# Graph attention with a residual layer norm: own orders for the first and last step, a one-instruction normalisation, and a reordered middle

**Profiler page.** One profiled execution on the slowest core, in us unless ns is written; L12 is line 12 of the kernel. 1 busy time (PEld: TensorE's weight loads), 2 busy tenths in 40 slices (PEclk: granted clock), 3 DMA queues, 4 the chain that ended last, 5 costly groups with the idle time before them and its releaser, 6 DMA issues.

```text
span 579.4 us, 9615 instructions
## 1 busy us (share of the span) xinstructions
PE 539.9 (93%) x2824; PEld 267.9 (46%) x2824; DVE 466.4 (81%) x830; ACT 506.8 (87%) x907; POOL 431.4 (74%) x219
## 2 busy tenths in 40 slices
PE   5486799999999999999999999999999999899883
PEld 2233354545454454545544454545454554444331
DVE  1485577998889888989889888988999888888384
ACT  3033699999999999999999999999999999999991
POOL 5400457698896979697997979697988979798924
PEclk9656799999999999999999999999999999999998
DMA  3995686359955997369945997289744995331011
GB/s 138 213 248 132 162 203 164 94 140 231 205 137 112 212 230 187 86 160 257 186 128 115 229 223 182 58 186 259 164 145 115 231 207 137 110 75 39 2 36 37
DMA packets 111491, 89.45 MB, mean 154 GB/s; under 512 B 75984, under 2 KB 93008, under 8 KB 111440
## 3 DMA queue, kind: packets, MB, share of 16 engines
q1 hardware_dynamic: 110576, 87.13, 63.0%
q0 software_dynamic: 576, 1.57, 1.2%
q10 hardware_dynamic: 288, 0.13, 0.1%
HBM read 42.40 MB, written 4.46 MB: 81 GB/s over the span
## 4 chain that ended last, share of the span: by engine, by line
PE 81%; issue 7%; POOL 4%; SPq 3%; ACT 2%; DMA 2%; DVE 1%; ACTq 0%; POOLq 0%; DVEq 0%
PE job L494 22%; PE scores L469 20%; PE heads_acc L479 19%; PE scores L468 7%; PE job L500 5%; PE job L523 4%; SPq L314 2%; PE job L507 2%; PE job L535 2%; POOL prob_sums L328 2%; ACT probs L558 1%; DMA adj_in<-adj 1%; DMA wk_sb<-wk 1%; POOL concat L423 1%; POOL rstd L430 1%
## 5 line engine op out<-in xcount | busy, mean ns | idle before, releaser
L635 DVE CUSTOM_DVE_ANT_0 masked_scores<-job,mask 128x1024 bf16<-128x1024 f32 x256 | 302.7, 1219 | 24.1 <-PE job L494 21.2
L558 ACT ACTIVATE probs<-scores 128x512 f32<-128x512 f32 x512 | 281.8, 601 | 21.7 <-PE scores L469 17.9
L469 PE MATMUL scores<-q_stack,k_stack 97*128 97x512 f32 x512 | 228.0, 497 | 6.5 <-ACT scores L567 4.5
L328 POOL TENSOR_TENSOR prob_sums<-probs 128x2048 f32<-128x2048 f32 x30 | 138.1, 4602 | 104.2 <-ACT probs L558 101.4
L328 POOL TENSOR_TENSOR prob_sums<-prob_sums,probs 128x2048 f32<-128x2048 f32 x45 | 206.8, 4596 | 11.3 <-ACT probs L558 6.3
L494 PE MATMUL job<-k_stack,q_stack 96*128 96x512 f32 x512 | 178.7, 433 | 12.5 <-DMA k_stack<-k_lo 6.5
L567 ACT ACTIVATE scores<-mask_cols 128x512 f32<-128x512 bf16 x272 | 160.8, 616 | 3.3
L494 PEld LDWEIGHTS job<-k_stack,q_stack 96*128 96x128 f32 x512 | 95.2, 200 | 86.4 <-DVE row_max L635 37.4
L479 PE MATMUL heads_acc<-probs,values 128*32 128x512 f32 x1024 | 130.3, 604 | 0.0
L469 PEld LDWEIGHTS scores<-q_stack,k_stack 97*128 97x128 f32 x512 | 99.1, 194 | 66.2 <-ACT probs L558 32.1
L593 ACT ACTIVATE mask<-adj_in,masked 128x1024 bf16<-128x1024 int32 x64 | 73.5, 1150 | 22.8 <-DMA adj_in<-adj 16.6
(11 more groups left out here) (48 smaller groups left out, 282.1 us busy)
## 6 DMA issues: line engine op xcount, KB each, us to landing
adj_in<-adj SPq DMA_DIRECT2D x64, 512.0 KB, 4.3
q_stack<-q_hi SPq DMA_DIRECT2D x64, 128.0 KB, 4.2
k_stack<-k_hi SPq DMA_DIRECT2D x56, 128.0 KB, 2.7
x_t<-x_cols SPq DMA_DIRECT2D x8, 512.0 KB, 3.9
q_stack<-q_lo SPq DMA_DIRECT2D x32, 128.0 KB, 3.8
x_res<-x SPq DMA_DIRECT2D x16, 256.0 KB, 4.0
out<-y_norm SPq DMA_DIRECT2D x16, 256.0 KB, 3.0
k_stack<-k_lo SPq DMA_DIRECT2D x28, 128.0 KB, 3.2
```

Of the source, the lines that this page charges most:

```text
L328: ops.tensor_tensor(prob_sums[:, i].rearrange("p h n -> p (h n)"), before.rearrange("p h n -> p (h n)"), probs[:, g % RING].rearrange("p h ...
L469: nc.tensor.matmul(bank[:], k_stack[par][:, h, mt * P:mt * P + P], q_stack[par][:, half, h, :], start=False, stop=True, skip_group_check=t ...
L558: nc.scalar.activation(probs[:, (t // H) % RING, t % H, :], scores[(s * TILES + t) % 3][:], ACT.Exp, scale=SCALE).then_inc(probs_ready, 1)
L635: nc.vector.tensor_tensor_reduce(out=masked_scores[:, slot, :], in0=job[slot][:], in1=mask[:, c, :], scale=1.0, scalar=LOWEST, op0=ALU.sub ...
```

**Timings so far.**

| what | before |
|---|---|
| time, median of 3 runs (lowest, highest) | 582.08 us (581.16, 584.35) |
| profiled execution: its time, its span | 581.25 us, 579.4 us |
| busy share of the span: PE, DVE, ACT, POOL | 93%, 81%, 87%, 74% |
| mask matmuls on PE; masks written by ACT; by DVE | 192; 272; 48 |
| first score tile's matmul starts | 49.5 us |
| last step's last exponential ends | 565.8 us |
| end of the chain: offset computed by POOL, 0.20 us | at 575.45 us |
| then two y_norm blocks on ACT, 0.88 us, beside two on DVE, 0.60 us | both from 575.68 us |

**Computes.**

```
# B=8 graphs, N=1024 nodes, E=128, H=4 heads, DK=32; adj is 8 x 1024 x 1024 int32, about 1.6% ones
Q, K, V = einsum('bnd,hde->bhne', x, Wq / Wk / Wv)
scores  = einsum('bhne,bhme->bhnm', Q, K) / sqrt(32)
scores  = where(adj[:, None] > 0, scores, -inf)
heads   = einsum('bhnm,bhme->bhne', softmax(scores, -1), V)
y       = x + concat(heads) @ Wo.T + bo
out     = (y - mean(y)) / sqrt(var(y) + 1e-5)      # over the last axis
```

**Change tried.** Three things. (1) The order: steps 0 and 15 each get a table of their own, and the middle table is reordered. (2) Which engine writes the mask into a score tile is now chosen for the first, the middle and the last steps apart: DVE 7, 3, 8 tiles (before: 3 everywhere), ACT 11, 16, 8 (before: 17 everywhere), and so PE by a matmul 14, 13, 16 (before: 12 everywhere). (3) The normalisation is (y - mean) * rstd in one instruction with both values as per-partition operands; the negated mean (ACT) and the offset (POOL) are gone, and the last step's four blocks are all done by DVE, where before ACT did two. The startup ahead of step 0 has the same list of work.

```
 TABLE = [   # middle steps, reordered; an excerpt of after
+    (0, ("cols", 1, 0)), (0, ("fill", "k", 2)), (0, ("fill", "q", 0)), (0, ("cols", 1, 1)), (1, ("fill", "k", 0)),
+    (1, ("max", 1, 1, 0)), (2, ("max", 1, 1, 1)), (3, ("values", 6)), (3, ("fill", "k", 1)), (3, ("fill", "q", 1)),
...
+    (26, ("stats",)), (26, ("add", 6)), (26, ("max", 2, 0, 0)), (28, ("max", 2, 0, 1)), (28, ("values", 4)),
+    (28, ("values", 5)), (29, ("max", 2, 0, 2)), (31, ("add", 7)), (31, ("pow",)), (31, ("max", 2, 0, 3)),
 ]
+FIRST_TABLE = [
+    (0, ("cols", 1, 0)), (0, ("mask", 1, 2)), (0, ("max", 1, 0, 2)), (0, ("mask", 1, 3)), (1, ("max", 1, 0, 3)),
+    (1, ("max", 1, 1, 0)), (1, ("max", 1, 1, 1)), (2, ("max", 1, 1, 2)), (2, ("cols", 1, 3)), (3, ("cols", 1, 1)),
+    (4, ("q",)), (4, ("copy", "q")), (5, ("k",)), (6, ("copy", "k")), (6, ("low", "q")), (7, ("low", "k")),
...
+LAST_TABLE = [
+    (0, ("values", 6)), (6, ("values", 7)), (8, ("norm", 2)), (10, ("denoms",)), (10, ("drain",)),
+    (11, ("turn", "denoms")), (12, ("add", 1)), (13, ("values", 0)), (14, ("values", 1)), (15, ("values", 2)),
+    (15, ("divide",)), (17, ("recip",)), (18, ("values", 3)), (19, ("add", 2)), (19, ("pow",)), (22, ("add", 3)),
+    (22, ("add", 5)), (25, ("project",)), (27, ("add", 6)), (28, ("values", 4)), (29, ("values", 5)),
+    (30, ("stats",)),
+]
-BY_VECTOR = (4, 7, 28)
+BY_VECTOR = ((7, 9, 17, 25, 26, 28, 29),
+             (4, 8, 25),
+             (2, 3, 7, 8, 9, 10, 11, 13))
-BY_SCALAR = (5, 6, 8, 9, 10, 11, 12, 13, 17, 22, 23, 24, 25, 27, 29, 30, 31)
-EARLY = (5, 6, 8, 11, 13, 17, 24, 31)
+BY_SCALAR = ((4, 5, 6, 10, 11, 14, 16, 18, 22, 23, 30),
+             (3, 5, 6, 9, 10, 11, 12, 18, 19, 20, 24, 26, 27, 29, 30, 31),
+             (12, 14, 15, 16, 19, 27, 30, 31))
+EARLY = ((4, 6, 11, 18, 22, 23, 30),
+         (3, 6, 10, 12, 20, 27, 31),
+         (12, 14, 15, 16, 27, 30))
...
-        for j, item in TABLE:
+        for j, item in FIRST_TABLE if s == 0 else LAST_TABLE if s == LAST else TABLE:
...
+        def of_step(sets, s):
+            return sets[0 if s == 0 else 2 if s == LAST else 1]
+        def written(sets, s, t):
+            return sum(len(of_step(sets, i)) for i in range(s)) + sorted(of_step(sets, s)).index(t) + 1
...
                 if item[0] == "norm" and s - item[1] < LAST:
-                    pool.wait_ge(offset_ready, to + 1)
+                    pool.wait_ge(rstd_ready, to + 1)
                     for c in range(NB):
-                        nc.gpsimd.tensor_scalar(y_norm[:, to % 2, c, :], y[:, c, :], rstd[:, c:c + 1], offset[:, c:c + 1],
-                                                ALU.mult, ALU.add).then_inc(norm_ready, 1)
+                        nc.gpsimd.tensor_scalar(y_norm[:, to % 2, c, :], y[:, c, :], moments[:, c, 0:1], rstd[:, c:c + 1],
+                                                ALU.subtract, ALU.mult).then_inc(norm_ready, 1)
...
-                    nc.gpsimd.tensor_tensor(offset[:], minus_mean[:], rstd[:], ALU.mult).then_inc(offset_ready, 1)
...
-                if kind == "pow":
-                    nc.scalar.mul(minus_mean[:], moments[:, :, 0], -1.0).then_inc(minus_mean_ready, 1)
-                if kind == "norm" and s - item[1] == LAST:
-                    for c in range(NB // 2):
-                        nc.scalar.activation(y_norm[:, to % 2, c, :], y[:, c, :], ACT.Identity, scale=rstd[:, c:c + 1],
-                                             bias=offset[:, c:c + 1]).then_inc(norm_ready, 1)
...
-                    for c in range(NB // 2, NB):
-                        nc.vector.tensor_scalar(y_norm[:, (s - 1) % 2, c, :], y[:, c, :], rstd[:, c:c + 1], offset[:, c:c + 1],
-                                                ALU.mult, ALU.add).then_inc(norm_ready, 1)
+                    for c in range(NB):
+                        nc.vector.tensor_scalar(y_norm[:, (s - 1) % 2, c, :], y[:, c, :], moments[:, c, 0:1], rstd[:, c:c + 1],
+                                                ALU.subtract, ALU.mult).then_inc(norm_ready, 1)
```

More of the change, by code:

```diff
@@ L21 @@
 TABLE = [
[L22 to L31, removed]
@@ L32 @@
-    (23, ("add", 6)), (23, ("low", "k")), (23, ("add", 7)), (23, ("copy", "v")), (24, ("project",)),
-    (25, ("mask", 2, 1)), (26, ("values", 3)), (26, ("max", 2, 0, 0)), (27, ("max", 2, 0, 1)), (27, ("stats",)),
-    (28, ("values", 4)), (28, ("values", 5)), (29, ("max", 2, 0, 2)), (31, ("max", 2, 0, 3)), (31, ("pow",)),
-]
-BY_VECTOR = (4, 7, 28)
-VECTOR_ADDS = (3,)
-BY_SCALAR = (5, 6, 8, 9, 10, 11, 12, 13, 17, 22, 23, 24, 25, 27, 29, 30, 31)
-EARLY = (5, 6, 8, 11, 13, 17, 24, 31)
-GPSIMD_MASKS = ()
+    (0, ("cols", 1, 0)), (0, ("fill", "k", 2)), (0, ("fill", "q", 0)), (0, ("cols", 1, 1)), (1, ("fill", "k", 0)),
@@ new lines @@
+    (1, ("max", 1, 1, 0)), (2, ("max", 1, 1, 1)), (3, ("values", 6)), (3, ("fill", "k", 1)), (3, ("fill", "q", 1)),
+    (3, ("max", 1, 1, 2)), (4, ("mask", 1, 2)), (6, ("max", 1, 1, 3)), (7, ("drain",)), (7, ("values", 7)),
+    (7, ("denoms",)), (8, ("turn", "denoms")), (8, ("max", 1, 2, 0)), (10, ("max", 1, 2, 1)), (10, ("values", 0)),
+    (11, ("max", 1, 2, 2)), (11, ("fill", "q", 2)), (13, ("max", 1, 2, 3)), (13, ("mask", 1, 3)),
+    (15, ("cols", 1, 2)), (15, ("max", 1, 3, 0)), (16, ("max", 1, 3, 1)), (17, ("values", 1)), (17, ("fill", "q", 3)),
@@ new lines @@
+    (18, ("recip",)), (18, ("max", 1, 3, 2)), (18, ("fill", "k", 3)), (19, ("max", 1, 3, 3)), (20, ("shift",)),
+    (20, ("cols", 1, 3)), (20, ("shift_row",)), (21, ("norm", 2)), (21, ("add", 1)), (21, ("add", 2)),
+    (22, ("add", 3)), (22, ("v",)), (22, ("q",)), (22, ("mask", 2, 0)), (22, ("copy", "q")), (22, ("low", "q")),
+    (23, ("k",)), (23, ("values", 2)), (23, ("copy", "v")), (23, ("copy", "k")), (24, ("low", "k")),
+    (24, ("divide",)), (24, ("project",)), (25, ("values", 3)), (25, ("mask", 2, 1)), (26, ("add", 5)),
@@ new lines @@
+    (26, ("stats",)), (26, ("add", 6)), (26, ("max", 2, 0, 0)), (28, ("max", 2, 0, 1)), (28, ("values", 4)),
+    (28, ("values", 5)), (29, ("max", 2, 0, 2)), (31, ("add", 7)), (31, ("pow",)), (31, ("max", 2, 0, 3)),
+]
+FIRST_TABLE = [
+    (0, ("cols", 1, 0)), (0, ("mask", 1, 2)), (0, ("max", 1, 0, 2)), (0, ("mask", 1, 3)), (1, ("max", 1, 0, 3)),
+    (1, ("max", 1, 1, 0)), (1, ("max", 1, 1, 1)), (2, ("max", 1, 1, 2)), (2, ("cols", 1, 3)), (3, ("cols", 1, 1)),
+    (4, ("q",)), (4, ("copy", "q")), (5, ("k",)), (6, ("copy", "k")), (6, ("low", "q")), (7, ("low", "k")),
+    (8, ("max", 1, 1, 3)), (8, ("values", 0)), (8, ("values", 1)), (9, ("fill", "q", 0)), (9, ("max", 1, 2, 0)),
+    (10, ("fill", "q", 1)), (12, ("fill", "k", 2)), (12, ("max", 1, 2, 1)), (12, ("max", 1, 2, 2)),
+    (13, ("fill", "k", 0)), (14, ("fill", "k", 1)), (14, ("fill", "q", 2)), (14, ("max", 1, 2, 3)),
+    (15, ("max", 1, 3, 0)), (15, ("values", 2)), (16, ("add", 1)), (16, ("max", 1, 3, 1)), (17, ("fill", "q", 3)),
+    (19, ("add", 2)), (19, ("cols", 1, 2)), (19, ("max", 1, 3, 2)), (20, ("max", 1, 3, 3)), (21, ("shift",)),
+    (21, ("v",)), (22, ("fill", "k", 3)), (22, ("add", 3)), (23, ("shift_row",)), (23, ("copy", "v")),
+    (23, ("values", 3)), (24, ("values", 4)), (24, ("mask", 2, 0)), (25, ("values", 5)), (25, ("add", 5)),
+    (27, ("add", 6)), (27, ("max", 2, 0, 0)), (27, ("mask", 2, 1)), (29, ("max", 2, 0, 1)), (29, ("max", 2, 0, 2)),
+    (31, ("max", 2, 0, 3)), (31, ("add", 7)),
+]
@@ L86, in build_kernel @@
               + [("mask", 2, 0), ("shift",), ("shift_row",), ("max", 2, 0, 0), ("max", 2, 0, 1), ("mask", 2, 1)])
-    FIRST = [(0, ("max", 1, 0, 2)), (1, ("max", 1, 0, 3)), (3, ("q",)), (3, ("copy", "q")), (3, ("low", "q")),
-             (6, ("k",)), (6, ("copy", "k")), (6, ("low", "k")), *((8 + h, ("fill", which, h)) for h in range(H) for which in "qk")]
     AFTER = ([("denoms",), ("turn", "denoms"), ("values", LAST, MT - 1), ("recip",), ("drain",), ("norm", 2)]
@@ L98, in order @@
         after = {j: [] for j in range(TILES)}
-        for j, item in FIRST if s == 0 else ():
-            after[j].append(item)
-        denoms_at = next(j for j, item in TABLE if item == ("denoms",))
-        for j, item in TABLE:
+        for j, item in FIRST_TABLE if s == 0 else LAST_TABLE if s == LAST else TABLE:
             kind, arg = item[0], item[1] if len(item) > 1 else None
-            if kind in ("q", "k") or kind in ("copy", "low") and arg in ("q", "k"):
+            if kind == "values":
+                item, wanted = ("values", s if arg < MT - 2 else s - 1, arg), True
+            elif s in (0, LAST):
+                wanted = True
+            elif kind in ("q", "k") or kind in ("copy", "low") and arg in ("q", "k"):
                 wanted = s % 2 == 1 and s < STEPS - 3
             elif kind == "fill":
-                wanted = s % 2 == 0 and 0 < s < STEPS - 2
+                wanted = s % 2 == 0 and s < STEPS - 2
             elif kind == "v" or arg == "v":
@@ L112, in order @@
                 wanted = s + arg < STEPS
```

(55 more changed lines are left out.)

**Estimate beforehand.** The prediction took PE and ACT as both near their limit in the middle and ACT as full in the last step. Gains of 2 (middle), 3.5 (last step) and 2 (step 0) sum to 7.5 us: 574.5 us, range 568 to 582.

**Effect.** New time over old: 0.9925, so faster.

| what | before | changed |
|---|---|---|
| time, median | 582.89 us (20 runs, 579.13 to 587.53) | 578.30 us (20 runs, 576.53 to 580.35) |
| ratio, 95% interval | | 0.9925 [0.9904, 0.9945] |
| profiled execution: time, span | 581.25, 579.4 us | 576.85, 574.9 us |

The account below looks back on a forecast made before the run.

Parts of the forecast that it names:

- that term: Step 0: six mask writes fewer on ACT and an earlier k job give back about 2 us.
- their 0.59 us each: ACT's time for one mask write (110.0 us over 186), used to price the writes taken from ACT.
- I take a small gain: Middle steps: PE and ACT nearly balanced afterwards, so 0.15 us gained a step, about 2 us over fourteen.
- The strongest rival of the forecast: Middle: PE binds, matmuls add 3.3 us, order 0.2 a step; ends give 2: 586 us; slower given 0.10.
- Its mechanism: Last step: ACT, full at 7.82 of 8 us, writes nine masks fewer (5.3 us); 3.5 us gained after waits.
- the tail, forecast as nothing net: Final chain: offset's 0.2 us and hand-over saved, but DVE does four 0.3 us blocks instead of two.

**Why the prediction was right in direction and range and wrong in most of its terms.**

Forecast: 574.5 us, range 568 to 582, faster. Measured: 578.3 us, 4.4 us less than before (ratio 0.9925 [0.9904, 0.9945]), where 7.5 had been forecast. That it came this near is partly luck: step 0 gave 2.8 us more than forecast, while steps 1 to 14, the last step and the tail together gave 7.3 us less. (A step is half a graph, 16 in all; each has 32 score tiles and as many exponentials on ACT.)

**The main cause is step 0 and TensorE's clock.** Step 0 went from 40.3 to 35.5 us in the profiled executions, the largest gain of all pieces. With step 0's old order and mask writers alone put back the changed kernel took 579.97 us (ratio to before 0.9982 [0.9951, 1.0013]), so its gain in time was no longer clear of zero. The forecast had 2 us there, from six mask writes fewer on ACT and an earlier projection of k. It named the granted clock of 0.71 in that step but gave no price to a change of it; that term was mis-sized, at 2 us for 4.8. In the kernel before, PE waited 1.5 us for DVE to make q's low part (q less its rounded high part) and was granted half clock from 60.2 us on, then 1.5 us for k's low part and was granted half clock from 67.0 us on, each time for 3.4 us. In the changed kernel it waited for 1.2 us in the whole step, and the clock, once up from the startup, stayed full. The eight profiled executions line up:

| kernel | half clock within step 0, us | falls to half clock within it | step 0, us | less half of the first column |
|---|---|---|---|---|
| changed | 2.2 | 0 | 35.5 | 34.4 |
| changed, middle as before | 2.7 | 0 | 35.6 | 34.2 |
| changed, one more ACT write in the middle | 2.7 | 0 | 35.6 | 34.3 |
| before, with 14 added matmuls in step 0 | 3.1 | 0 | 37.6 | 36.0 |
| before | 9.6 | 2 | 40.3 | 35.5 |
| changed, step 0 as before | 11.0 | 2 | 41.1 | 35.6 |
| before, new normalisation | 11.5 | 2 | 41.2 | 35.5 |
| changed, step 0's writers as before | 11.8 | 1 | 41.5 | 35.6 |

(The first column is from the trace's clock records between step 0's first exponential and step 1's; what no fall accounts for is the end of the startup's half clock, which reaches into the step; the last column takes half of a half-clock stretch as lost.) So by estimate some 3.7 us of step 0's 4.8 are the clock and 1.1 us is the step's own.

That the clock is a cause and not a companion is shown in the profiled execution of the kernel before with 14 matmuls (3.3 us), whose result nothing reads, added where PE waited: the two half-clock stretches vanished, step 0 fell to 37.6 us, and the kernel, with more work, took 580.13 us (ratio 0.9973 [0.9946, 1.0000], an interval that ends at no gain). The executions of one unchanged kernel point the same way: over 30 runs of the kernel before, the granted clock lies between 0.951 and 0.964 and the span between 583.4 and 576.9 us, with a correlation of 0.92 between the span and the time at half clock (twice the missing share times the span), and a slope of 0.37 us per us. The median clock was 0.957 in them and 0.961 in the 20 runs of the changed kernel. That is 49.9 us at half clock against 45.0, and so 2.5 us of the gain with half the time lost, or 1.8 by the slope of 0.37.

How much of the gain in the timed runs is step 0's clock stays open: with step 0 put back the median clock of ten runs was 0.963, above the changed kernel's, and three of them at 0.966 took 578.7 to 579.2 us where the changed kernel at 0.966 took 576.9. Only the profiled executions tell where the half clock lay, and the one with step 0 put back was the slowest of its ten.

The Trainium skill, "TensorE: Matmul & The Clock Gate", section "HAM oscillation — how this bites in real kernels", puts the cost at the throttled time times one half. The slope across the eight executions, from 2.2 and 35.5 to 11.8 and 41.5 us, is 0.62, so the traces agree within what else differs. Its section "A second HAM failure mode: psum-queue depth-cycling" says that short idle spots between groups of matmuls, if frequent, make the clock swing. The two falls behind waits of 1.5 us each agree; the waits of 1.5 us in step 13 that no fall followed, told below, do not.

**The new order alone does not do it.** With step 0's new order and its old writers (the engines that write the mask into each score tile) the kernel took 582.96 us (ratio 1.0017 [0.9998, 1.0035]), and PE waited 3.1 us for ACT's mask writes; with order and writers both old it took 579.97 us. New order with new writers leaves PE no wait over 0.9 us. So in the new order the new writers are needed, and the forecast was right that ACT's mask writes count here, but for keeping PE fed and not for their 0.59 us each. Whether the new writers would do it in the old order was not tried.

**The middle went the other way.** The forecast took 2 us off, on the reading that PE and ACT were about equally near their limits; steps 1 to 14 grew by 3.1 us. The step that failed is "I take a small gain": the rows showed PE without idle time in 35 us and ACT with 0.8, and that should have been settled for PE. ACT's idle time grew to 1.8 us in 35 and nobody used it. The strongest rival of the forecast priced just this, fourteen matmuls of 0.23 us, 3.3 us (the product is 3.2). With the middle steps' old order and writers put back the step got 0.25 us shorter, near one matmul's 0.23. The other 0.07 us of a step's growth is the new normalisation's: with it alone in the old kernel a middle pair took 64.36 us for 64.23. That the matmul and not the order makes the 0.25 is argued from the size alone. Giving one write (tile 22) back to ACT made PE wait 0.8 us a step and the kernel 587.8 us, so it could not tell them apart. Nor did the old middle make the kernel measurably faster (577.83 us, ratio to before 0.9949 [0.9918, 0.9979]); one place of its step 13, where PE was busy for 1.50 of 3 us, was followed by half clock and cost 1.5 us in the profiled execution.

**The last step gave less.** Its mechanism was right: ACT was the full engine, nine writes fewer took 2.3 us off the time from its first to its last exponential, for 3.5 forecast. But the tail, forecast as nothing net, grew by 1.0 us. The forecast priced the new normalisation where DVE does it (0.3 us a block) and POOL's not at all. On POOL, (y - mean) * rstd takes 0.79 us a block where y * rstd + offset took 0.45. In the last step POOL's four blocks of the step before, which must be done before the final y may be written, keep DVE waiting for 1.47 us, where before it waited 0.45 us for the projection; the difference is the tail's 1.0 us. The slower form alone does not make the tail longer: with the normalisation alone in the old kernel DVE waited 0.40 us for POOL in that place, the tail stayed at 14.2 us and the kernel at 581.8 (ratio 1.000 [0.9972, 1.0029]). In the last step's new order, DVE's layer-norm statistics also reach POOL 1.0 us after the last exponential's end, where before they came as it ended. By estimate that order alone would have cost nothing either: with blocks of 1.75 us in all POOL would have ended at 565.6 us, before DVE was ready for the final y, at 566.0. So it takes both; a run with only one of them in the new last step was not made.

The sum: -4.8 + 3.1 - 2.3 + 1.0 = -3.0 us, and -1.5 us more in the startup, which is scatter (49.1 to 51.4 us in the eight profiled executions). The interval of the timed runs is -5.6 to -3.2 us. Step 0's share is itself uncertain: in its old form it took 41.1 and 41.2 us in two other profiled executions, against 35.5 and 35.6 in its new form, 5.6 us, but by the timed ratios 3.3 us came back when it was put back (0.9982 for 0.9925).

**What to carry to other kernels.**

Where the granted clock is under 1.00 in the middle of work, look at PE's busy time in the stretch just before. Here two waits of 1.5 us were each followed by 3.4 us at half clock; filling them with useful work helped to shorten the step by 4.8 us, and filling them with matmuls into a free bank by 2.7 us, though the whole kernel then gained only 0.27%. When two engines both seem full, ask which has no idle time at all, and be slow to move work to it, however much the other is relieved: here a step grew by about the matmul that was added. Price an operation on the engine that runs it in the stage where it ends last; a form that costs DVE nothing may cost POOL three quarters more.

**What the runs showed of the hardware that was not expected.**

- POOL's tensor_scalar on 128x128 f32 with two per-partition operands took 452 ns (median) as multiply-add and 792 ns as subtract-multiply with the mean read from a strided pair; DVE took 343 and 340 ns for the same two. Whether the operation or the operand's place makes it was not tried.
- Adding 14 matmuls (3.3 us) to the kernel before made its step 0 2.7 us shorter in the profiled execution, with 6.5 us less at half clock.
- The same waits did not always bring the clock down. In step 13 PE waited 1.5 us for ACT in the kernel before, in it with the new normalisation, in it with the added matmuls, and in the changed kernel with the old middle; half clock followed in the last two of these four profiled executions. With step 0's old writers in the changed kernel, PE was busy for 3.73 of 5 us from 85 us on and the clock stayed full.
